# A score folded into the exponential, joined products, and a third convolution tile for ScalarE in every other slot

## The chip, the cores and the metric

The kernel runs on one core of a Trainium2 chip. The metric is the device time of one execution in microseconds. TensorE (PE) multiplies matrices, VectorE (DVE), ScalarE (ACT) and GpSimd (POOL) do elementwise work, SyncE (SP) only issues DMAs here.

## What is computed

```python
# layer 0, on 16 images of 128 channels and 32 x 32 pixels
out[n, co] = -sum_k |patch(x)[n, k] - w[co, k]|           # adder convolution, 128 x 9 terms, twice
out = relu(bn1(adder2d(x, w1))); out = bn2(adder2d(out, w2))
x = relu(out * sigmoid(fc2(relu(fc1(mean(out))))) + x)
# attention over the 1024 tokens of an image, each of 128 numbers, after a layer norm
h = tanh(q[:, :, None, :] + k[:, None, :, :] + bh)
e = einsum('bqkd,d->bqk', h, Wa) + ba
e = exp(e - max(e)) * mask          # mask: the three keys around each query
t = t + (e / (sum(e) + EPS)) @ t_normed
# spectral unit on the tokens, after a layer norm
U = causal convolution of u with 16 filters, and with their alternating twins
out = U_plus @ (s * M_plus) + U_minus @ (s * M_minus) + three recent tokens @ M_u,   t = t + out
```

The maximum in the softmax runs over all 1024 keys, so that the tanh of every pair of tokens is needed. The spectral unit has four lengths (1024, 512, 256 and 128 tokens), each with its own matrices, weighed and summed.

## The kernel before, in words

**Convolutions.** Each |x - w| is a relu pair: one tile of 128x1024 is made per tap and output channel, TensorE sums it over the input channels into the PSUM tensor `acc`. There are 32 units (16 images, two convolutions), each of 32 slots. In a slot, one output channel of each of four groups is made: a *quad* is four tiles, one per group, of 128x1024. The first three units (plan `FIRST`) have six quads a slot; the other 29 (plan `STEADY`) have five, with `base` the tap of each, `add` a second tap that VectorE adds to it, and `act` the groups whose tile ScalarE makes. In STEADY GpSimd makes all four tiles of quads 0 to 3 and two of quad 4 (L583: minimum and maximum in one tensor_scalar), ScalarE the other two of quad 4 (L719, a relu with bias), and VectorE adds the second tap to quads 0 to 3 (L948). The quads lie in a ring of five (`RING`): a maker waits until TensorE has consumed the quad five before. TensorE takes them strictly in order (L1086). Where ScalarE made the tile, the sign of the weight's part differs, so the setup (L824 to L833) corrects the bias by the sum of the weights, per channel.

**Attention, beside the convolutions.** Quads of tanh (L705, four tiles of 128x1024 each, two buffers) are made by ScalarE and summed by TensorE into `e_ps` (L1099). Four of them go into a slot, one behind each of the first four relu quads; 32 make one tile of 128 queries, so a tile ends every eight slots (at slots 8, 16, 24 and 0 of the next unit). There `score` (L858 to L875) runs on VectorE, behind its first quad of the slot: L861 takes the maximum out of `e_ps`, L871 the three diagonals, L873 takes off `ba` (128x1), L874 sums the diagonals (128x3), L875 subtracts the maximum and writes to `scores3` (128x3). TensorE may open `e_ps` again when L871 is done. When all eight tiles of an image are scored, `finish` takes the exponential (L648, 128x24) on ScalarE and VectorE and TensorE apply it. `post` is the gate, residual and layer norm of a finished convolution; its L908 clips 128x1024, its L920 is a reciprocal. At slot 16 TensorE does `linear` (L1108 to L1120). At the start of a unit ScalarE evicts the sums of the one before (L642 or L658), behind two tanh quads and its relu tiles, and TensorE can begin the new unit only then.

**Order of units.** After six units written out, a loop runs over pairs of units (`walk`): the second convolution of image i with `finish` of an older image, then the first of image i + 2 with `post`. Two units follow, and `solo`, in which two tiles of tanh run with no convolution.

**Tail.** `stage` runs the spectral unit image by image. Per image and filter (32 of them) TensorE does the filter sums of both parities (L1251, eight matmuls into `xps`), then the mixing of the filter before (L1261: for each parity four matmuls of 256, 128, 64 and 64 columns into `acc`, where parity p has bank p). Each fp32 matmul shows as two records. VectorE (L1018) and ScalarE (L781) copy the sums to `conv_out`. L1238 adds the three recent tokens, L1034 the residual. What is left of the tanh tiles is spread over the first images: three a filter in images with three tiles, two in those with two. In an image with tiles a tanh quad stands behind each of the two filter sums, and further ones behind the mixing.

## Time and profile before

| | |
|---|---|
| median of 3 runs (lowest, highest) | 25200.63 us (25164.54, 25267.71) |
| profiled execution, its own time | 25197.11 us |
| its span, first to last instruction | 25195.3 us |
| TensorE, busy | 21248.0 us (84%) |
| VectorE, busy | 21160.1 us (84%) |
| ScalarE, busy | 20756.4 us (82%) |
| GpSimd, busy | 19555.9 us (78%) |
| mean granted TensorE clock | 0.970 of 2.4 GHz |

Four engines show nearly the same share over the whole span, which mixes two parts: up to about 20620 us the convolutions with GpSimd at work, and behind it a tail in which GpSimd does nothing. So the shares are to be read by stretches. The units can be told apart by ScalarE's evictions: those of L642 stand at 2084.21, 12686.75 and 14007.62 us, that of the last unit (L658) at 20620.17.

### The profile page before, as it was taken

To read this page: it belongs to the slowest core of one execution; us is meant where nothing else is said; L and a number is where in the kernel's file an instruction comes from. 1 tells how busy PE (TensorE), PEld (TensorE's weight loads), DVE (VectorE), ACT (ScalarE), POOL (GpSimd) and SP (SyncE) were. 2 spreads that over 40 slices of the span, in tenths; PEclk is the share of its full clock that TensorE was granted. 3 is DMA by queue.
4 is the path that set the end of the run, shared out by engine and by line. 5 is a ranking of instruction groups with operands and counts; after the bars stand their busy time and mean duration, and the time that the engine had idled before them with its cause. 6 is when DMAs were issued, how large, how long until landed. Compare 5 with 4: busy or idle time off the path is not lost.

```text
span 25195.3 us, 439070 instructions
## 1 busy us (share of the span) xinstructions
PE 21248.0 (84%) x168474; PEld 7358.0 (29%) x168474; DVE 21160.1 (84%) x18089; ACT 20756.4 (82%) x20079; POOL 19555.9 (78%) x17886
## 2 busy tenths in 40 slices
PE   7778888888888888888888888888888879999999
PEld 1212222222222222222222222222222224457777
DVE  9999999999999999999999999999999981111111
ACT  8879999999999999999999999999999899960000
POOL 8999999999999999999999999999999960000000
PEclk9999999999999999999999999999999999999999
DMA  0000000000000000000000000000000000011111
GB/s 10 1 2 2 2 4 2 4 2 4 2 4 2 2 4 2 4 1 4 2 4 2 4 2 4 2 4 2 4 2 3 2 19 19 23 30 44 44 43 42
DMA packets 239941, 225.16 MB, mean 9 GB/s; under 512 B 145454, under 2 KB 163630, under 8 KB 237774
## 3 DMA queue, kind: packets, MB, share of 16 engines
q1 hardware_dynamic: 237422, 195.96, 3.0%
q8 instruction: 1390, 22.77, 0.4%
q14 instruction: 777, 6.37, 0.1%
q0 software_dynamic: 352, 0.07, 0.0%
HBM read 170.74 MB, written 16.86 MB: 7 GB/s over the span
## 4 chain that ended last, share of the span: by engine, by line
POOL 38%; DVE 29%; PE 18%; issue 12%; ACT 2%; POOLq 0%; DVEq 0%; DMA 0%; ACTq 0%; SPq 0%
POOL arena L583 38%; DVE arena L948 23%; PE xps L1251 9%; PE acc L1261 4%; DVE arena L875 4%; PE e_ps L1099 3%; PE acc L1086 2%; ACT arena L705 1%; DVE arena L861 1%; PE acc L1238 0%; DVE xps L920 0%; DVE arena L874 0%; POOLq L577 0%; PE xps L1207 0%; DVE arena L896 0%
## 5 line engine op out<-in xcount | busy, mean ns | idle before, releaser
L583 POOL TENSOR_SCALAR arena<-arena 128x1024 f32<-128x1024 f32 x17856 | 19541.6, 1125 | 1042.9 <-PE acc L1086 998.7
L948 DVE SCALAR_TENSOR_TENSOR arena<-xps,arena 128x992 f32<-128x992 f32 (+1 forms) x16000 | 18711.0, 1249 | 188.5 <-POOL arena L583 170.8
L705 ACT ACTIVATE arena<-arena 128x1024 f32 (+1 forms) x16384 | 17191.7, 1139 | 1677.3 <-PE e_ps L1099 1666.2
L1086 PE MATMUL acc<-arena 128*32 128x512 f32 x83456 | 10064.7, 609 | 3321.7 <-DVE arena L948 3310.1
L1099 PE MATMUL e_ps<-arena 128*32 128x512 f32 x65536 | 7910.7, 601 | 319.0 <-ACT arena L705 311.5
L1086 PEld LDWEIGHTS acc<-arena 128*32 128x32 f32 x83456 | 2418.0, 111 | 10551.8 <-DVE arena L948 6202.6
L1099 PEld LDWEIGHTS e_ps<-arena 128*32 128x32 f32 x65536 | 2036.2, 111 | 5352.6 <-issue 4216.4
L719 ACT ACTIVATE arena<-arena 128x1024 f32<-128x1024 f32 x3008 | 3258.6, 1142 | 238.1 <-PE acc L1086 238.0
L1018 DVE COPY arena<-xps 128x512 f32<-128x512 f32 x640 | 442.4, 691 | 3442.1 <-PE xps L1251 3441.8
L1251 PE MATMUL xps<-arena 128*128 128x512 f32 (+3 forms) x8192 | 2360.0, 438 | 19.7 <-issue 13.9
L781 ACT ACTIVATE arena<-xps 128x512 f32<-128x512 f32 x384 | 229.3, 597 | 2411.3 <-PE xps L1251 2411.3
L1251 PEld LDWEIGHTS xps<-arena 128*128 128x128 f32 x8192 | 1443.8, 190 | 1035.5 <-issue 700.4
L1261 PE MATMUL acc<-arena 128*128 128x64 f32 (+2 forms) x8192 | 1197.0, 300 | 0.0
L1261 PEld LDWEIGHTS acc<-arena 128*128 128x128 f32 x8192 | 1115.6, 191 | 160.9 <-issue 108.1
L875 DVE TENSOR_SCALAR arena<-arena 128x3 f32 (+1 forms) x128 | 963.5, 7527 | 16.5 <-DVE arena L874 8.4
L861 DVE TENSOR_SCALAR_CACHE_REDUCE arena<-e_ps,arena 128x1024 f32<-128x1024 f32 x128 | 163.2, 1275 | 89.1 <-PE e_ps L1099 89.1
L1047 PE MATMUL acc<-arena 128*128 128x512 bf16 x64 | 32.2, 606 | 234.5 <-ACT arena L658 115.6
L1108 PE MATMUL acc<-arena 128*128 128x512 f32 (+1 forms) x384 | 170.0, 592 | 0.0
L895 DVE TENSOR_TENSOR xps<-xps,arena 128x1024 f32<-128x1024 f32 x48 | 58.6, 1221 | 78.1 <-PE xps L1127 78.1
L982 DVE RECIPROCAL arena<-arena 128x1024 f32<-128x1024 f32 x17 | 111.2, 6544 | 5.6 <-ACT arena L765 5.6
L1238 PE MATMUL acc<-arena 128*128 128x64 f32 (+2 forms) x768 | 107.9, 300 | 0.0
L920 DVE RECIPROCAL xps<-arena 128x1024 f32<-128x1024 f32 x16 | 104.7, 6543 | 2.8 <-ACT arena L674 2.8
(137 smaller groups left out, 1804.6 us busy)
## 6 DMA issues: line engine op xcount, KB each, us to landing
arena<-padded_filters SPq DMA_DIRECT2D x512, 256.5 KB, 3.1
arena<-in_x SPq DMA_DIRECT2D x32, 512.0 KB, 5.6
arena<-tokens_after_attention SPq DMA_DIRECT2D x17, 512.0 KB, 4.5
arena<-arena SPq DMA_DIRECT2D x16, 512.0 KB, 5.4
tokens_after_attention<-arena SPq DMA_DIRECT2D x16, 512.0 KB, 4.7
out<-arena SPq DMA_DIRECT2D x16, 512.0 KB, 4.2
arena<-in_L_ffn_M_phi_plus SPq DMA_DIRECT2D x16, 256.0 KB, 2.9
arena<-in_L_ffn_M_phi_minus SPq DMA_DIRECT2D x16, 256.0 KB, 3.4
```

Source lines behind the costliest of these rows:

```text
L583: last = v.tensor_scalar(slot_tile(un, s, q, grp).rearrange("p (h w) -> p h w", h=H), tap_of(src, p.base[q]), BIG, nw[:, c, p.base[q], o:o ...
L705: last = nc.scalar.activation(tring[:, (r % TRING) * GROUPS + j, :], kT[:, bass.ds(at, HW)], ACT.Tanh, bias=qT[:, bass.ds(at + (tile * P + ...
L719: last = nc.scalar.activation(hw(slot_tile(un, s, q, grp)), tap_of(src, tap), ACT.Relu, bias=nact[:, c, ACT_TAPS.index(tap), o:o + 1])
L781: nc.scalar.activation(conv_out[:, n % 3, 1, :], xps[:, HALF:HW], ACT.Copy).then_inc(filt_copied[1], 1)
L861: s.did(v.tensor_scalar(ep, e_ps[:, :], col["ba"], None, ALU.add, ALU.max, accum_out=m_cur))
L875: s.link(dve, v.tensor_scalar(scores3[:, bass.ds(parity(img) * (TILES * 3) + 3 * k, 3)], e_cur, m_cur, None, ALU.subtract))
L948: last = v.scalar_tensor_tensor(here(t), there(xbuf(xk)), nw[:, c, tap, o:o + 1], here(t), ALU.max, ALU.add)
L1018: v.tensor_copy(conv_out[:, n % 3, par, :], xps[:, par * HALF:(par + 1) * HALF]).then_inc(filt_copied[par], 1)
L1086: last = mm(acc[ROWS * grp:ROWS * (grp + 1), k * BANK:(k + 1) * BANK], hot, slot_tile(un, s, q, grp)[:, k * BANK:(k + 1) * BANK], start=Fa ...
L1099: last = mm(e_ps[ROWS * j:ROWS * (j + 1), k * BANK:(k + 1) * BANK], hot, tring[:, (r % TRING) * GROUPS + j, k * BANK:(k + 1) * BANK], star ...
L1251: last = mm(xps[:, par * HALF + i * P:(par + 1) * HALF], u[:, src, i, :], f[:, lead:lead + HALF - i * P], start=(i == 0), stop=(i == TB - ...
L1261: last = mm(acc[:, par * HALF + lo:par * HALF + hi], mf[:, k, odd, r, :], conv_out[:, n % 3, par, lo:hi], start=False, stop=(n == NK - 1), ...
```

## The change

Five edits. `score` ends with L874's reduction, that writes to `scores3` itself, and with the maximum's step, which now writes ba - max to a column `minus_max` of its own; L875 is gone, and so are the two waits behind these steps. `finish` takes the exponential tile by tile (eight instructions of 128x3) with that column as bias. In every odd slot of the STEADY units ScalarE makes three tiles of quad 4 and GpSimd one (`odd`, `act_in`); the bias is corrected for these channels in the setup. In the tail, `acc` is laid out by position instead of by parity (bank k has positions 256 k to 256 k + 255 of both parities), so that a mixing matmul takes both parities at once, four of 512, 256, 128 and 128 columns a filter in place of eight; the final addition is made in two halves. The tanh tiles left for the tail are spread over six images (2, 2, 2, 2, 2, 1) in place of four (3, 3, 3, 2).

```diff
@@ -39,6 +39,11 @@
     add: tuple
+    odd: tuple = ()
+    def act_in(self, s, q):
+        return self.act[q] + (self.odd if s % 2 and self.act[q] else ())
@@ -59,7 +64,7 @@
-STEADY = Plan((0, 2, 5, 6, 8), ((), (), (), (), (0, 1)), (4, 1, 7, 3, None))
+STEADY = Plan((0, 2, 5, 6, 8), ((), (), (), (), (0, 1)), (4, 1, 7, 3, None), odd=(2,))
@@ -79,7 +84,7 @@
 TOEP = 4
-TAIL = 5
+TAIL = 7
@@ -170,8 +175,8 @@
         fc1T, fc2T = take(8), take(P)
-        colv = take(28)
-        scores3 = take(2 * TILES * 3)
+        colv = take(30)
+        scores3, minus_max = take(2 * TILES * 3), take(2 * TILES)
@@ -200,11 +205,11 @@
         row = small[0:1, 8:40].rearrange("p (a b) -> p a b", b=4)
-        m_cur, e_cur = small[:, 40:41], small[:, 41:44]
+        m_cur = small[:, 40:41]
...
             ["g1", "b1", "m1", "v1", "g2", "b2", "m2", "v2", "fc2b", "bh", "wa", "ba", "sc1", "bi1",
-             "sc2", "bi2", "sw", "fc1b", "tmp", "bi1f", "bi2f", "mf", "gate", "th", "all"])}
+             "sc2", "bi2", "sw", "fc1b", "tmp", "bi1f", "bi2f", "mf", "gate", "th", "all", "odd"])}
@@ -238,7 +243,7 @@
-        SCORE = 5
+        SCORE = 4
@@ -250,7 +255,7 @@
         CONSTS = 22
-        DVE_SETUP = 52
+        DVE_SETUP = 60
@@ -374,11 +379,13 @@
             n = n_img
-            image(0, [(n - 2, 5), (n - 2, 6), (n - 2, 7)], None)
-            image(1, [(n - 1, 0), (n - 1, 1), (n - 1, 2)], n - 2)
-            image(2, [(n - 1, 3), (n - 1, 4), (n - 1, 5)], None)
-            image(3, [(n - 1, 6), (n - 1, 7)], None)
-            image(4, [], n - 1)
+            image(0, [(n - 2, 5), (n - 2, 6)], None)
+            image(1, [(n - 2, 7), (n - 1, 0)], None)
+            image(2, [(n - 1, 1), (n - 1, 2)], n - 2)
+            image(3, [(n - 1, 3), (n - 1, 4)], None)
+            image(4, [(n - 1, 5), (n - 1, 6)], None)
+            image(5, [(n - 1, 7)], None)
+            image(6, [], n - 1)
@@ -577,7 +584,7 @@
                         for grp in range(GROUPS):
-                            if grp in p.act[q]:
+                            if grp in p.act_in(s, q):
@@ -644,8 +651,11 @@
                 act.sem_inc(act_turn, 1)
-                of_image = scores3[:, bass.ds(parity(img) * (TILES * 3), TILES * 3)].rearrange("p (t j) -> p t j", j=3)
-                nc.scalar.activation(expd[:, :, 0:3], of_image, ACT.Exp).then_inc(fin_act, 1)
+                at = parity(img)
+                for t in range(TILES):
+                    last = nc.scalar.activation(expd[:, t, 0:3], scores3[:, bass.ds(at * (TILES * 3) + 3 * t, 3)], ACT.Exp,
+                                                bias=minus_max[:, bass.ds(at * TILES + t, 1)])
+                last.then_inc(fin_act, 1)
@@ -714,7 +724,7 @@
                 act.wait_ge(ring_used, ring_free(un, s, q))
-                for grp in p.act[q]:
+                for grp in p.act_in(s, q):
@@ -828,6 +838,13 @@
                         s.link(dve, v.scalar_tensor_tensor(col["sw"][rows_, :], col["tmp"][rows_, :], 2.0, col["sw"][rows_, :], ALU.mult, ALU.add))
+                        for grp in p.odd:
+                            more = slice(ROWS * grp, ROWS * (grp + 1))
+                            s.link(dve, v.tensor_reduce(col["odd"][more, :], ident[more, ROWS * grp + 1:ROWS * (grp + 1):2], AX.X, ALU.add))
+                            s.link(dve, v.tensor_reduce(col["tmp"][more, :], w_raw[c][more, :].rearrange("p (i t) -> p i t", t=TAPS)[:, :, p.base[q]],
+                                                        AX.X, ALU.add))
+                            s.link(dve, v.tensor_tensor(col["tmp"][more, :], col["tmp"][more, :], col["odd"][more, :], ALU.mult))
+                            s.link(dve, v.scalar_tensor_tensor(col["sw"][more, :], col["tmp"][more, :], 2.0, col["sw"][more, :], ALU.mult, ALU.add))
@@ -870,9 +887,8 @@
                 s.link(dve, last)
-                s.link(dve, v.tensor_scalar(m_cur, m_cur, col["ba"], None, ALU.subtract))
-                s.link(dve, v.tensor_reduce(e_cur, prod, AX.X, ALU.add))
-                s.link(dve, v.tensor_scalar(scores3[:, bass.ds(parity(img) * (TILES * 3) + 3 * k, 3)], e_cur, m_cur, None, ALU.subtract))
+                s.did(v.tensor_scalar(minus_max[:, bass.ds(parity(img) * TILES + k, 1)], m_cur, col["ba"], -1.0, ALU.subtract, ALU.mult))
+                s.did(v.tensor_reduce(scores3[:, bass.ds(parity(img) * (TILES * 3) + 3 * k, 3)], prod, AX.X, ALU.add))
@@ -1031,8 +1047,11 @@
                 dve.wait_ge(out_stored, (b + 1) * 16)
-                v.tensor_tensor(result.rearrange("p (t a) -> p t a", a=2), residual.rearrange("p (t a) -> p t a", a=2),
-                                acc[:, :].rearrange("p (a t) -> p t a", a=2), ALU.add).then_inc(result_ready, 1)
+                for k in range(BANKS):
+                    mine = slice(k * BANK, (k + 1) * BANK)
+                    last = v.tensor_tensor(result[:, mine].rearrange("p (t a) -> p t a", a=2), residual[:, mine].rearrange("p (t a) -> p t a", a=2),
+                                           acc[:, mine].rearrange("p (a t) -> p t a", a=2), ALU.add)
+                last.then_inc(result_ready, 1)
@@ -1229,14 +1248,19 @@
+            def positions(lo, hi):
+                k = lo // (HALF // 2)
+                return acc[:, k * BANK:(k + 1) * BANK].rearrange("p (a t) -> p a t", a=2)[:, :, lo - k * HALF // 2:hi - k * HALF // 2]
...
                             for r, (lo, hi) in enumerate(SEGS):
-                                mm(acc[:, par * HALF + lo:par * HALF + hi], mu[:, tap, r, :], uT[:, src, 1 + lo - back:1 + hi - back],
-                                   start=(tap == 0 and r == 0), stop=False, skip_group_check=True)
+                                mm(positions(lo, hi)[:, par, :], mu[:, tap, r, :], uT[:, src, 1 + lo - back:1 + hi - back],
+                                   start=(par == 0 and tap == 0 and r < 2), stop=False, skip_group_check=True)
@@ -1256,10 +1280,9 @@
                         pe.wait_ge(filt_copied[par], b * NK + (n + 1))
-                    for par in range(2):
-                        for r, (lo, hi) in enumerate(SEGS):
-                            last = mm(acc[:, par * HALF + lo:par * HALF + hi], mf[:, k, odd, r, :], conv_out[:, n % 3, par, lo:hi],
-                                      start=False, stop=(n == NK - 1), skip_group_check=True)
+                    for r, (lo, hi) in enumerate(SEGS):
+                        last = mm(positions(lo, hi), mf[:, k, odd, r, :], conv_out[:, n % 3, :, lo:hi],
+                                  start=False, stop=(n == NK - 1), skip_group_check=True)
@@ -1269,7 +1292,7 @@
                     filter_sums(n, 1)
-                    if beside:
+                    if beside[1:]:
```

## Rows read from the trace of the kernel before

In rows of busy time by stretch (groups 3, 4 and 8) the columns are: the stretch, its length, busy time and number of instructions of PE, PEld, DVE, ACT and POOL, the granted TensorE clock, the DMA share and GB/s.

**Rows 1.** The page: the chain that ended last, shares by engine and line.

```profile
POOL arena L583 38%; DVE arena L948 23%; PE xps L1251 9%; PE acc L1261 4%; DVE arena L875 4%; PE e_ps L1099 3%; PE acc L1086 2%; ACT arena L705 1%; DVE arena L861 1%; PE acc L1238 0%; DVE xps L920 0%; DVE arena L874 0%; POOLq L577 0%; PE xps L1207 0%; DVE arena L896 0%
```

**Rows 2.** The page: costliest groups; busy us, mean ns, idle before and its releaser.

```profile
L583 POOL TENSOR_SCALAR arena<-arena 128x1024 f32<-128x1024 f32 x17856 | 19541.6, 1125 | 1042.9 <-PE acc L1086 998.7
L948 DVE SCALAR_TENSOR_TENSOR arena<-xps,arena 128x992 f32<-128x992 f32 (+1 forms) x16000 | 18711.0, 1249 | 188.5 <-POOL arena L583 170.8
L705 ACT ACTIVATE arena<-arena 128x1024 f32 (+1 forms) x16384 | 17191.7, 1139 | 1677.3 <-PE e_ps L1099 1666.2
...
L875 DVE TENSOR_SCALAR arena<-arena 128x3 f32 (+1 forms) x128 | 963.5, 7527 | 16.5 <-DVE arena L874 8.4
```

**Rows 3.** Busy time by stretch: units 4 to 31, and one pair.

```profile
2084.21:20620.17 18535.96, 15238.09 (x130768) 4105.19 (x130768) 18337.73 (x15329) 16993.16 (x16327) 17631.88 (x16116) 0.96 0.01 3
...
12686.75:14007.62 1320.87, 1089.14 (x9344) 293.34 (x9344) 1307.72 (x1097) 1215.16 (x1169) 1260.57 (x1153) 0.97 0.01 3
```

**Rows 4.** Busy time of two neighbouring stretches of eight slots.

```profile
12853.91:13007.34 153.43, 131.23 (x1149) 35.89 (x1146) 152.47 (x135) 149.02 (x144) 150.25 (x138) 1.00 0.01 2
13007.34:13172.68 165.34, 140.47 (x1190) 36.45 (x1193) 163.17 (x135) 149.46 (x145) 157.39 (x145) 0.97 0.00 1
```

**Rows 5.** VectorE by line (duration ns min/median/max), and one of the timeline.

```profile
L873 DVE TENSOR_SCALAR arena<-arena x128: 211/214/216, 1766.4 to 22530.6; 128x1 f32<-128x1 f32 x128
...
L875 DVE TENSOR_SCALAR arena<-arena x128: 228/7734/11151, 1767.3 to 22531.4; 128x3 f32 x96, 128x3 f32<-128x3 f32 x32
...
L908 DVE TENSOR_SCALAR arena<-arena x16: 695/1666/12417, 1482.2 to 20774.2; - x12, 128x1024 f32<-128x1024 f32 x4
...
13007.34 11.03 DVE L875 TENSOR_SCALAR arena<-arena 128x3 f32 x1
```

**Rows 6.** GpSimd's timeline: start, length, in brackets idle time before.

```profile
13694.48 157.45 POOL L583 TENSOR_SCALAR arena<-arena 128x1024 f32<-128x1024 f32 x144 [7.72 <-PE acc L1086]
```

**Rows 7.** ScalarE: the pair's waits (total, times, longest), then its timeline.

```profile
ACT arena L705 <- PE e_ps L1099: 105.2, 36, 14.7
...
12694.62 4.27 ACT L705 ACTIVATE arena<-arena 128x1024 f32 x4 [6.69 <-PE e_ps L1099]
...
12703.40 0.20 ACT L648 ACTIVATE arena<-arena 128x24 f32 x1
...
12991.09 16.73 ACT L705 ACTIVATE arena<-arena 128x1024 f32 x16
13007.72 2.18 ACT L719 ACTIVATE arena<-arena 128x1024 f32<-128x1024 f32 x2
13015.14 4.26 ACT L705 ACTIVATE arena<-arena 128x1024 f32 x4 [5.24 <-PE e_ps L1099]
...
13194.65 6.35 ACT L705 ACTIVATE arena<-arena 128x1024 f32 x6 [14.66 <-PE e_ps L1099]
```

**Rows 8.** The tail: TensorE's timeline, images with three, two and no tiles, L1034.

```profile
24121.50 2.31 PE L1261 MATMUL acc<-arena 128*128 128x256 f32 x16
24123.65 4.53 PE L1251 MATMUL xps<-arena 128*128 128x512 f32 x16
24128.02 2.31 PE L1261 MATMUL acc<-arena 128*128 128x256 f32 x16
...
21327.83:21755.55 427.72, 421.70 (x2678) 215.69 (x2678) 74.83 (x102) 407.02 (x390) 0.00 (x0) 1.00 0.08 24
22181.19:22533.22 352.03, 351.89 (x2117) 194.77 (x2118) 64.37 (x87) 267.54 (x253) 0.00 (x0) 1.00 0.09 28
23861.99:24083.29 221.30, 219.77 (x1088) 162.82 (x1088) 36.55 (x41) 21.00 (x34) 0.00 (x0) 1.00 0.15 44
...
L1034 DVE TENSOR_TENSOR arena<-arena,acc 128x1024 f32<-128x1024 f32 x16 | 19.5, 1220 | 37.0 <-PE acc L1261 37.0
```

**Rows 9.** The setup on VectorE: two linked steps in a row, then the next.

```profile
53.51 0.38 DVE L828 TENSOR_REDUCE arena<-arena 128x1 f32<-128x128 f32 x1
...
54.11 0.38 DVE L828 TENSOR_REDUCE arena<-arena 128x1 f32<-128x128 f32 x1
```

## The prediction

> **What bounds the kernel now.** I read the chain that ended last first, then the costliest groups, then the time from one unit to the next, then one unit by stretches of eight slots (in which one attention tile of 32 tanh quads is made), and last the tail. The chain [rows 1] lies mostly on GpSimd's L583 and VectorE's L948, with TensorE's L1251 and L1261 for the tail, and it has one odd entry: 4% on L875, a VectorE instruction on three numbers a row. The groups [rows 2] show it: 128 of them, 963.5 us, 7.5 us each. Its neighbour L873, one number a row, takes 0.21 us every time, while L875 takes from 0.23 to 11.15 [rows 5].
>
> Where do these 7.5 us lie? Units 4 to 31, the steady part with tanh, take 18535.96 us, so 1324.0 us for each of 14 pairs, and a pair out of the middle 1320.87 [rows 3]. In it VectorE is busy 1307.72 us, GpSimd 1260.57, ScalarE 1215.16, so VectorE sets the pace, lock-ups included. Two neighbouring stretches of eight slots tell it [rows 4]: the one that opens with an L875 of 0.51 us lasts 153.43 us with VectorE busy 152.47; the next, that opens with one of 11.03 us [rows 5], lasts 165.34, with VectorE busy 163.17 and GpSimd 157.39. GpSimd's own row [rows 6] has 144 tiles in 157.45 us behind an idle time of 7.72. So L875 waits until GpSimd has filled the ring and stops; then both start again. I take it that the two engines exclude each other here, and that 128x3 from SBUF to SBUF falls under that where 128x1 does not.
>
> The Trainium skill says (SBUF — State Buffer, Who interferes with whom) that a tensor_scalar in a two-port mode and GpSimd take a shared port pair in turn, "for the whole instruction". The trace agrees that there is a lock, but the wait is ten tiles of GpSimd long, not one. By the page's wording alone removing L875 would be worth about one tile each, 128 x 1.1 = 140 us, an estimate.
>
> **The change part by part.** (1) *Score.* L875 goes and its subtraction moves into the bias of ScalarE's exponential; L874's reduction writes the scores itself, and L873 writes its 128x1 result, negated, to a column chosen by the image. Price of the L873 form: 0.21 us as now [rows 5], taken as unchanged by the new address; upper bound the 11 us that L875 pays. VectorE needs about 152.0 us for eight plain slots (152.47 less 0.51) [rows 4].
>
> (2) *Third tile.* With L875 alone gone, GpSimd's 144 tiles x 1.0934 = 157.45 us [rows 6] would set the stretch. Four of them go to ScalarE: 140 x 1.0934 = 153.1. ScalarE's tile costs (13007.72 - 12991.09)/16 = 1.0394 us [rows 7], so its stretch is (128 + 16 + 4) x 1.0394 = 153.8 us. All three are now within 2 us (152.0, 153.1, 153.8); ScalarE is last in plain stretches, and it also carries the evictions and the layer norm steps. Per pair: 1215.16 [rows 3] + 32 x 1.0394 = 1248.4.
>
> (3) *Exponential in eight parts.* One L648 takes 0.20 us [rows 7]; seven more per pair add 1.4 us on ScalarE: 1249.8.
>
> (4) *Waits that stay on ScalarE.* Of the 105.2 us for which its tanh waits for TensorE in the pair [rows 7], five are 10 to 15 us long and each follows an L875 (the 14.66 us one is shown); they go, some 60 us. Two kinds are no child of L875: at each unit's start TensorE can't begin until ScalarE has evicted the sums, and ScalarE then waits 6.69 us; at slot 16 TensorE does the linear products first, and ScalarE waits 5.24 us. Twice each in a pair: 23.9 us, and now on the bounding engine, so in full: 1273.7. Of the remaining 21 us or so of short waits, in stretches where VectorE does its extra steps (boxes, layer norm, the products of a finished image), I keep 4, because with the three engines this near each other a burst on one is not wholly absorbed by a ring of five quads. A pair: 1277.7, between 1263 (busy time and the unit starts alone) and 1309 (first rival). VectorE's L908, 128x1024 from SBUF to SBUF, takes 1.67 us in the median, but up to 12.42 [rows 5]: it meets the same lock. Gain: 14 x (1324.0 - 1277.7) = 648 us.
>
> (5) *Joined products.* In a plain image of the tail TensorE does 16 records of L1251's filter sums in 4.37 us and 16 of L1261's mixing in 2.15 [rows 8]. The sums have 2 x 2 x (512 + 384 + 256 + 128) = 5120 columns: 0.854 ns a column. The mixing has 2048, which at that rate is 1.75 us; the other 0.40 is what its eight 64-column records cost above their columns. Joined, each record has both parities: 8 records of 512, 256, 128 and 128 columns, 2048 as before and none short. So 1.75 us, 0.40 less, x 32 = 12.9 us an image, x 16 = 206. The bounds: nothing saved, if reading and writing in two runs costs what the short ones did; not below the column rate. TensorE is busy 219.77 of 221.30 us in such an image [rows 8], so it counts in full.
>
> (6) *Tiles spread over seven images.* Images took 427.72 us with three tiles, 352.03 with two, 221.30 with none [rows 8]; 65.4 us a tile where there are two, 68.8 where there are three (three tiles are 12.5 us of tanh per filter on ScalarE, so both engines bind). Before: 3 x 427.72 + 352.03 + 12 x 221.30 = 4291. After, without the joining: 5 x 352.03 + 286.7 + 10 x 221.30 = 4260. Together with (5): 4054, a gain of 237.
>
> (7) *Small ones.* The final addition becomes two per image; at worst each costs a whole L1034, 1.22 us [rows 8], 20 us in all if nothing hid it; but TensorE has the next image's two filter sums to do meanwhile (it waits for the result only ahead of L1238), so 0, with that cover gone 20. The setup gets eight linked steps on the path of all engines; a pair of such steps takes 54.11 - 53.51 = 0.60 us [rows 9], so 2.4 us. The three first units are untouched.
>
> **Sum**, against the profiled execution's own time 25197.1 (its span 25195.3 and 1.8 around it; the median of the runs is 25200.6, practically the same): 25197 - 648 - 237 + 2 = 24314, I say 24310, 3.5% less.
>
> **Rivals.** *A, the two engines alternate.* In an even slot GpSimd makes 18 tiles, 19.68 us; in an odd one ScalarE makes 19, 19.75. If the ring and the two tanh buffers don't carry half a microsecond from slot to slot, a slot takes 19.72 instead of 19.23: 64 x 0.49 = 31 us a pair, 14 x 31 = 439: 24745. For it: three tight rates. Against it: before, VectorE kept 99% with GpSimd at 19.68 in every slot, behind a stretch of 153.43. *B, joined products save nothing*: 24310 + 206 = 24515. *C, L908 meets a GpSimd that is never stopped by L875*: 12.42 instead of 1.67 us in each pair, 14 x 10.75 = 150: 24460. *D, the lock moves on* to the new L873, or whatever stands there: only the tail is gained, 24960. Against it: 128 times 0.21. [...] *E, slower:* ScalarE's 105.2 us of waits in a pair stay as they are although L875 is gone, because they come from TensorE's strict order of relu and tanh quads. ScalarE then sets 1249.8 + 105.2 = 1355 us a pair; 14 x 31 = 434 lost against 237 gained: 25394. It is slower than before as soon as over 91 us of the 105 stay. Against it: the five long waits stand right behind L875.
>
> **How the numbers follow.** My forecast 0.50 (its own range 24110 to 24490), A 0.15, B 0.10, C 0.10, D 0.04, something cheaper than the lower end 0.04, a mixture of D and E that ends within 0.5% 0.03, E 0.04. A change under 0.5%, 126 us, can't be told from none here. Faster 0.93, same 0.03, slower 0.04. The range 24100 to 24750 takes in the forecast, A at its edge, B and C.
>
> **What would show it.** The time from one unit's eviction to the one after the next: 1264 to 1290 us if right, 1309 for A, 1321 for D. ScalarE busy about 98% of a pair, idle behind TensorE some 25 us. L874's and L873's successors 0.55 and 0.21 us at every place. L583 at 17392 and L719's form at 3472 instructions. In the tail, a plain image at 208 us and 8 mixing records in 1.75 us (B: 221). I am wrong if VectorE or GpSimd, not ScalarE, has no idle time left in plain stretches, or if L908 takes 9 us or more.

## The result and the profile after

The changed kernel takes 24282.25 us (median of 3 runs, 24278.28 to 24284.15) against 25200.63 before: ratio 0.9631, 95% interval 0.9599 to 0.9664. The forecast was 24310. The profiled execution has a span of 24276.2 us, 919 us less than before, at a granted clock of 0.968 (0.970 before).

The page of the changed kernel, its chain by engine and line and its costliest groups; they answer to [rows 1] and [rows 2] (L590 was L583, L964 was L948, L715 was L705, L1275 and L1284 were L1251 and L1261):

```profile
PE xps L1275 9%; ACT arena L715 4%; PE acc L1284 4%; PE e_ps L1118 3%; DVE arena L964 1%; ACT arena L729 0%; PE acc L1262 0%; DVE arena L998 0%; PE xps L1226 0%; PE acc L1105 0%; DVE arena L999 0%; PE xps L1243 0%; PE xps L1146 0%; PE acc L1127 0%; DVE arena L924 0%
...
L590 POOL TENSOR_SCALAR arena<-arena 128x1024 f32<-128x1024 f32 x17392 | 19037.6, 1125 | 882.1 <-PE acc L1105 831.4
L964 DVE SCALAR_TENSOR_TENSOR arena<-xps,arena 128x992 f32<-128x992 f32 (+1 forms) x16000 | 18697.8, 1248 | 66.9 <-POOL arena L590 62.2
L715 ACT ACTIVATE arena<-arena 128x1024 f32 (+1 forms) x16384 | 17191.3, 1141 | 831.4 <-PE e_ps L1118 820.1
```

The chain by line adds up to under a quarter of the span and says little of the units this time; what tells is that ScalarE's idle time before its tanh tiles, nearly all of it behind TensorE, has halved (1677.3 to 831.4 us) and that VectorE hardly waits for GpSimd's tiles any more.

Busy time by stretch (columns as in [rows 3]): units 4 to 31, one pair of units, then three images of the tail with two, one and no tiles, which answer to [rows 3] and [rows 8]:

```profile
2086.20:19962.68 17876.48, 15301.37 (x130656) 4227.48 (x130768) 17417.71 (x15213) 17454.78 (x16867) 17140.09 (x15662) 0.96 0.01 3
12296.18:13572.80 1276.62, 1092.98 (x9336) 302.52 (x9344) 1244.81 (x1089) 1247.64 (x1208) 1225.72 (x1120) 0.96 0.01 3
...
21262.85:21599.93 337.08, 336.92 (x1859) 165.67 (x1861) 63.50 (x84) 275.54 (x261) 0.00 (x0) 1.00 0.10 29
21937.01:22209.87 272.86, 271.14 (x1345) 149.86 (x1346) 61.01 (x80) 132.95 (x125) 0.00 (x0) 1.00 0.13 35
23449.42:23655.03 205.61, 204.97 (x833) 133.98 (x832) 36.58 (x42) 21.00 (x34) 0.00 (x0) 1.00 0.16 46
```

A pair of units takes 17876.48 / 14 = 1276.9 us in place of 1324.0: 659.5 us gained. From the last unit's end to the end of the span it is 24276.2 - 19962.7 = 4313.5 us in place of 25195.3 - 20620.2 = 4575.1: 261.6 us gained. The start is 2.0 us later (2086.20 against 2084.21). That is the whole difference: 659.5 + 261.6 - 2.0 = 919.1.

In the pair ScalarE is now the busiest, 1247.64 us, but VectorE is only 3 us behind it, so the pair has to be read by stretches as well. From one score (L878) to the next, here for slots 24 to 32 of a unit, then for slots 0 to 8 of the unit with `post` and of the next one, with `finish`:

```profile
12771.12:12927.95 156.83, 133.70 (x1157) 35.38 (x1154) 151.77 (x133) 156.30 (x151) 153.15 (x141) 0.97 0.03 5
12927.95:13096.21 168.26, 144.92 (x1187) 39.33 (x1184) 166.12 (x142) 160.92 (x157) 153.77 (x141) 0.94 0.00 1
13566.36:13734.78 168.42, 142.23 (x1219) 41.91 (x1212) 167.50 (x145) 159.47 (x161) 155.00 (x143) 0.95 0.01 5
```

In the first ScalarE has 0.5 us idle and VectorE 5.1. In the other two it is VectorE that has nearly none left (2.1 and 0.9 us) and ScalarE 7.3 and 9.0. In the other six stretches of a pair together, ScalarE is idle for 12.7 us, GpSimd for 22.9 and VectorE for 29.0 (means of eleven pairs). So ScalarE sets the pace in six of the eight, and VectorE in the two that open a unit, where it has the steps of `post` and `finish` besides its tiles. One of these steps has become longer: the product of the exponentials with the reciprocal of their sum (L906 here, L890 before, 128x24, two SBUF tensors) takes 5.80 us in the median where it took 0.56. Over the images that end beside GpSimd that is some 70 us.

```profile
L890 DVE TENSOR_TENSOR arena<-arena x16: 182/558/570, 3444.1 to 22547.4; 128x24 f32<-128x24 f32 x16
...
L906 DVE TENSOR_TENSOR arena<-arena x16: 183/5802/7372, 3389.6 to 22224.5; 128x24 f32<-128x24 f32 x16
```

The waits of the same pair (total, times, longest), then ScalarE's timeline at a unit's start and at slot 16, which answer to [rows 7]:

```profile
POOL arena L590 <- PE acc L1105: 50.6, 28, 7.1
ACT arena L715 <- PE e_ps L1118: 28.2, 12, 6.8
DVE arena L878 <- PE e_ps L1118: 26.3, 6, 6.0
```

```profile
12304.17 8.43 ACT L715 ACTIVATE arena<-arena 128x1024 f32 x8 [6.80 <-PE e_ps L1118]
...
12624.40 16.75 ACT L715 ACTIVATE arena<-arena 128x1024 f32 x16 [3.82 <-PE e_ps L1118]
```

1247.6 + 28.2 is 1275.8 of 1276.6 us: ScalarE has no other idle time. That alone doesn't make it the bound, for any engine's busy and idle time add up to the pair. In the plain stretches VectorE now waits at the score (L878) for the tile of tanh to be summed. The remaining steps of the score, by line (duration ns min/median/max), and the clip of `post`; they answer to [rows 5]:

```profile
L890 DVE TENSOR_SCALAR arena<-arena x128: 212/214/217, 1766.5 to 22208.2; 128x1 f32 x96, 128x1 f32<-128x1 f32 x32
...
L891 DVE TENSOR_REDUCE arena<-arena x128: 542/549/558, 1766.6 to 22208.3; 128x384 f32 x96, 128x3 f32<-128x384 f32 x32
...
L924 DVE TENSOR_SCALAR arena<-arena x16: 693/716/11325, 1484.3 to 20118.0; - x12, 128x1024 f32<-128x1024 f32 x4
```

### The profile page after: what moved, and what is told of

Its sections match the earlier page's. It is cut to its first block and busy times, and to the rows that moved or that the text cites. A ratio compares the mean times of both kernels' runs of the same rounds, so it can differ in the third digit from the quotient of the medians.

```text
span 24276.2 us, 430385 instructions
## 1 busy us (share of the span) xinstructions
PE 21084.9 (87%) x164247; PEld 7020.9 (29%) x164378; DVE 20278.2 (84%) x18049; ACT 21217.7 (87%) x20595; POOL 19051.9 (78%) x17422
## 5 line engine op out<-in xcount | busy, mean ns | idle before, releaser
L590 POOL TENSOR_SCALAR arena<-arena 128x1024 f32<-128x1024 f32 x17392 | 19037.6, 1125 | 882.1 <-PE acc L1105 831.4
L964 DVE SCALAR_TENSOR_TENSOR arena<-xps,arena 128x992 f32<-128x992 f32 (+1 forms) x16000 | 18697.8, 1248 | 66.9 <-POOL arena L590 62.2
L715 ACT ACTIVATE arena<-arena 128x1024 f32 (+1 forms) x16384 | 17191.3, 1141 | 831.4 <-PE e_ps L1118 820.1
L1118 PE MATMUL e_ps<-arena 128*32 128x512 f32 x65536 | 8219.3, 621 | 1621.5 <-ACT arena L715 1612.1
L1105 PEld LDWEIGHTS acc<-arena 128*32 128x32 f32 x83456 | 2595.0, 112 | 8258.0 <-issue 5409.6
L1118 PEld LDWEIGHTS e_ps<-arena 128*32 128x32 f32 x65536 | 1987.1, 112 | 6908.3 <-issue 3864.5
L729 ACT ACTIVATE arena<-arena 128x1024 f32<-128x1024 f32 x3472 | 3746.3, 1144 | 238.8 <-PE acc L1105 238.8
L1034 DVE COPY arena<-xps 128x512 f32<-128x512 f32 x704 | 486.4, 692 | 3179.5 <-PE xps L1275 3179.3
L1275 PE MATMUL xps<-arena 128*128 128x512 f32 (+3 forms) x8192 | 2346.7, 435 | 8.7 <-DVE arena L1034 7.4
L1275 PEld LDWEIGHTS xps<-arena 128*128 128x128 f32 x8192 | 1447.0, 189 | 1009.5 <-issue 670.8
L1284 PE MATMUL acc<-arena 128*128 128x128 f32 (+2 forms) x4096 | 986.9, 382 | 0.0
L1284 PEld LDWEIGHTS acc<-arena 128*128 128x128 f32 x4096 | 651.7, 189 | 406.8 <-issue 377.4
L878 DVE TENSOR_SCALAR_CACHE_REDUCE arena<-e_ps,arena 128x1024 f32<-128x1024 f32 x128 | 164.0, 1281 | 454.6 <-PE e_ps L1118 454.6
L1262 PE MATMUL acc<-arena 128*128 128x64 f32 (+2 forms) x768 | 108.0, 300 | 0.0
L1262 PEld LDWEIGHTS acc<-arena 128*128 128x128 f32 x768 | 101.9, 191 | 9.3 <-issue 4.2
```

The lines of the kernel that those rows point to most:

```text
L590: last = v.tensor_scalar(slot_tile(un, s, q, grp).rearrange("p (h w) -> p h w", h=H), tap_of(src, p.base[q]), BIG, nw[:, c, p.base[q], o:o ...
L715: last = nc.scalar.activation(tring[:, (r % TRING) * GROUPS + j, :], kT[:, bass.ds(at, HW)], ACT.Tanh, bias=qT[:, bass.ds(at + (tile * P + ...
L729: last = nc.scalar.activation(hw(slot_tile(un, s, q, grp)), tap_of(src, tap), ACT.Relu, bias=nact[:, c, ACT_TAPS.index(tap), o:o + 1])
L964: last = v.scalar_tensor_tensor(here(t), there(xbuf(xk)), nw[:, c, tap, o:o + 1], here(t), ALU.max, ALU.add)
L1034: v.tensor_copy(conv_out[:, n % 3, par, :], xps[:, par * HALF:(par + 1) * HALF]).then_inc(filt_copied[par], 1)
L1105: last = mm(acc[ROWS * grp:ROWS * (grp + 1), k * BANK:(k + 1) * BANK], hot, slot_tile(un, s, q, grp)[:, k * BANK:(k + 1) * BANK], start=Fa ...
```

## The experiments

My theory before the runs: L875 locked VectorE and GpSimd against each other; with it gone ScalarE bounds the units, by its work and by fixed waits at a unit's start and at slot 16; the tail's gain is the shorter mixing. Rivals: the wait belongs to the place and not to the form; the third tile is what paid; the spread of the tiles made the tail's gain; the three engines, so near each other, bound together, so that nothing is to be had from ScalarE alone. "A pair" is the mean of units 4 to 31 unless a stretch is named. Where no range is given, a time is that of one execution; those of the kernel before lie between 25164.54 and 25267.71 us, so a difference of 60 us says little by itself and is read from the stretches.

The table has the runs on the units, in us: means over the same eleven pairs, from one score to another. "Six" are the six stretches of a pair without `post` and `finish`, together. "Clip" is the 128x1024 step of `post` (L908, later L924), "product" the 128x24 step of `finish` (L890, later L906).

| kernel | six | with `post` | with `finish` | clip | product |
|---|---|---|---|---|---|
| before | 980.3 | 174.5 | 170.1 | 1.6 | 0.6 |
| lock alone | 940.6 | 176.8 | 168.6 | 9.7 | 5.2 |
| third tile alone | 965.6 | 170.3 | 170.1 | 1.4 | 4.4 |
| changed | 940.2 | 168.2 | 168.6 | 1.0 | 6.0 |
| changed, without the third tile | 938.1 | 172.7 | 171.0 | 6.8 | 8.4 |
| changed, three of eight | 929.3 | 170.2 | 170.2 | 1.3 | 7.6 |
| early eviction | 941.1 | 167.5 | 163.2 | 1.6 | 0.6 |
| and split products | 937.6 | 167.5 | 163.2 | 1.6 | 0.6 |
| and three of eight | 928.5 | 168.1 | 163.2 | 2.2 | 0.6 |
| and two of eight | 925.0 | 173.6 | 171.3 | 7.7 | 8.7 |

In all of them VectorE has at most 3.6 us idle in the stretch with `post` and at most 1.1 in that with `finish`. A clip without a wait takes 0.7 us.

**The lock alone.** The kernel before with

```diff
-                s.link(dve, v.tensor_scalar(scores3[:, bass.ds(parity(img) * (TILES * 3) + 3 * k, 3)], e_cur, m_cur, None, ALU.subtract))
+                for j in range(3):
+                    last = v.tensor_scalar(scores3[:, bass.ds(parity(img) * (TILES * 3) + (3 * k + j), 1)], e_cur[:, j:j + 1], m_cur, None, ALU.subtract)
+                s.link(dve, last)
```

> The kernel before, where only L875, one subtraction of 128x3, is written as three of 128x1. Lock theory (128x3 from SBUF to SBUF has to exclude GpSimd, 128x1 does not): each of the three takes about 0.2 us, nothing waits 11 us, and a plain stretch of eight slots falls from 165.3 us to GpSimd's 157.5 (144 tiles of 1.0934), a pair of units from 1321 to some 1290, the whole to about 24765 us (24650 to 24850). Rival (the wait belongs to this place in the program, whatever stands there): the first of the three waits up to 11 us and the time stays at 25200.

Measured 24665.13 us, beside 25214.86 for the kernel before: 550 us gained by writing the same subtraction as three. The line of the three (L876 here), and the busy time of one pair:

```profile
L876 DVE TENSOR_SCALAR arena<-arena x384: 202/214/218, 1769.0 to 21995.5; 128x1 f32 x144, 128x1 f32<-128x1 f32 x48
```

```profile
13002.57:14295.19 1292.62, 1087.19 (x9336) 293.33 (x9344) 1265.90 (x1113) 1216.06 (x1169) 1262.21 (x1153) 0.98 0.01 3
```

None of 384 waits, at the same place. The rival falls: it was the form. GpSimd has no idle time in four of the eight stretches of a pair (1285.5 us in the mean). In the stretch with `post` VectorE sets the pace, and there another instruction now waits, the clip, that took 1.67 us in the kernel before:

```profile
L910 DVE TENSOR_SCALAR arena<-arena x16: 694/9701/12550, 1482.8 to 20237.2; - x12, 128x1024 f32<-128x1024 f32 x4
```

Taking L875 away alone shortens the six stretches by as much as the whole change does (940.6 and 940.2 us in the table), but the clip takes 8 us of it back.

**The third tile, without and alone.** The changed kernel with the tile back on GpSimd, and the kernel before with that part alone:

```diff
-STEADY = Plan((0, 2, 5, 6, 8), ((), (), (), (), (0, 1)), (4, 1, 7, 3, None), odd=(2,))
+STEADY = Plan((0, 2, 5, 6, 8), ((), (), (), (), (0, 1)), (4, 1, 7, 3, None))
-        DVE_SETUP = 60
+        DVE_SETUP = 52
```

> The changed kernel with GpSimd making both last tiles of quad 4 in every slot again. My theory: GpSimd sets the pace with 157.5 us a stretch in place of ScalarE's 154, so a pair takes about 1290 us in place of 1276.6 and the whole about 24470 us, with GpSimd's idle time near none in plain stretches. Rival (ScalarE's load is what matters, and the third tile only added to it): at or below 24282 us.

> The kernel before with the third tile of ScalarE alone; L875 stays. If L875 waits until GpSimd has filled the ring, a stretch lasts GpSimd's 153.1 us and its 7.7 us idle, 160.8 in place of 165.3, as long as the wait gets shorter with it: about 24850 us (24740 to 25000). If VectorE's wait stays at 11 us, the stretch stays at 152 + 11 to 13 and the time at 25150 to 25200. Rival (the parts add up, each as in the changed kernel): the difference that the third tile makes there, about 190 us, here too: 25010.

Measured 24339.65 us without the tile, only 57 more than the changed kernel and not 190; and 24926.83 with the tile alone, 288 less than the 25214.86 beside it. A pair without the tile, and its clip and product:

```profile
12961.81:14244.88 1283.07, 1081.52 (x9336) 294.48 (x9344) 1256.78 (x1089) 1218.85 (x1176) 1262.36 (x1153) 0.98 0.01 3
```

```profile
L906 DVE TENSOR_TENSOR arena<-arena x16: 183/5792/12095, 3393.0 to 22286.0; 128x24 f32<-128x24 f32 x16
...
L924 DVE TENSOR_SCALAR arena<-arena x16: 693/10743/12554, 1479.9 to 20177.9; - x12, 128x1024 f32<-128x1024 f32 x4
```

With the tile alone, the price of the lock at L875 (L886 here) fell by itself. Its line and a pair:

```profile
L886 DVE TENSOR_SCALAR arena<-arena x128: 228/2000/7324, 1766.0 to 22262.1; 128x3 f32 x96, 128x3 f32<-128x3 f32 x32
```

```profile
13176.46:14483.78 1307.32, 1107.85 (x9336) 306.16 (x9344) 1273.54 (x1097) 1246.72 (x1201) 1225.86 (x1120) 0.94 0.01 3
```

With fewer tiles GpSimd comes to its stop sooner, and the median wait is 2.0 us and not 7.7. So the parts overlap: in the units they gain 14 x (1324.0 - 1285.5) = 539 and 14 x (1324.0 - 1304.7) = 270 us alone, and 659 together. A pair without the tile takes 1281.4 us, 4.5 more than with it. By the table none of that lies in the six stretches: there GpSimd is the bound without the tile (2.3 us idle) and ScalarE with it (12.7), and the six take 938.1 and 940.2 us. What differs are the two stretches in which VectorE sets the pace: with GpSimd fuller, the clip and the product wait longer. So the third tile paid through the lock and not by unloading GpSimd.

**Which forms wait.** The changed kernel, behind L891, with one of these for each tile, `scr` and `ep` being scratch (first run; in the second the forms stand at other tiles):

```diff
+                if k == 1: v.tensor_scalar(scr[:, 0:1], ep[:, 0:1], col["ba"], None, ALU.subtract)
+                elif k == 2: v.tensor_scalar(scr[:, 0:2], ep[:, 0:2], col["ba"], None, ALU.subtract)
+                elif k == 3: v.tensor_scalar(scr[:, 0:3], ep[:, 0:3], col["ba"], None, ALU.subtract)
+                elif k == 4: v.tensor_tensor(scr[:, 0:3], ep[:, 0:3], ident[:, 0:3], ALU.subtract)
+                elif k == 5: v.tensor_copy(scr[:, 0:3], ep[:, 0:3])
+                elif k == 6: v.scalar_tensor_tensor(scr[:, 0:3], ep[:, 0:3], col["ba"], ident[:, 0:3], ALU.subtract, ALU.add)
```

> The changed kernel with one more VectorE instruction at the end of the score of tiles 1 to 6, a different form for each, whose result nobody uses: tile 1 tensor_scalar 128x1, 2 tensor_scalar 128x2, 3 tensor_scalar 128x3, 4 tensor_tensor 128x3, 5 copy 128x3, 6 scalar_tensor_tensor 128x3, all from SBUF to SBUF. My theory: 128x1 takes 0.2 us; 128x2 and 128x3 tensor_scalar and the copy wait, up to 11 us; the forms with two SBUF tensors (4 and 6) wait at most one tile of GpSimd, 1.1 us. Three of eight tiles with a wait: about 24282 + 16 x 3 x 5 = 24520 us (24300 to 24650). Rival (the lock is held for one instruction only, and what made L875 long was something else): every form under 1.5 us, 24300.

> The same as the run with one more VectorE instruction per score, with the forms at other tiles, since two of the tiles (2 and 6) end at a unit's last slot where GpSimd is about to stop anyway. Tiles 2, 4 and 6: tensor_scalar 128x3; 5: tensor_scalar 128x2; 3: tensor_tensor 128x3; 1: scalar_tensor_tensor 128x3. If the wait goes by the form and by when GpSimd stops: 128x3 at tile 4 takes 5 to 8 us, at tiles 2 and 6 only 1 and 3 us; 128x2 at tile 5 takes 7.5 us as the copy did there; tensor_tensor at tile 3 under 0.6 us; scalar_tensor_tensor at tile 1 under 0.6 us. If 128x2 is really exempt, 0.2 to 1.0 us at tile 5.

Measured 24514.2 and 24569.59 us. The first time is near the 24520 expected although the waits are spread otherwise than I had them: tile 6 waits and tile 2 hardly does. The added lines of the first run, tiles 1 to 6, then of the second (L894 tiles 2, 4, 6; L896 tile 5; L898 tile 3; L900 tile 1):

```profile
L894 DVE TENSOR_SCALAR arena<-arena x16: 203/204/206, 1928.1 to 21333.4; 128x1 f32<-128x1 f32 x16
...
L896 DVE TENSOR_SCALAR arena<-arena x16: 218/999/1006, 2084.9 to 21497.2; 128x2 f32<-128x2 f32 x16
...
L898 DVE TENSOR_SCALAR arena<-arena x16: 219/5115/7548, 2246.3 to 21670.6; 128x3 f32<-128x3 f32 x16
...
L900 DVE TENSOR_TENSOR arena<-arena x16: 151/379/479, 2410.3 to 21834.4; 128x3 f32<-128x3 f32 x16
...
L902 DVE COPY arena<-arena x16: 157/7545/7716, 2568.1 to 22007.7; 128x3 f32<-128x3 f32 x16
...
L904 DVE SCALAR_TENSOR_TENSOR arena<-arena x16: 213/3152/3178, 2733.6 to 22171.5; 128x3 f32<-128x3 f32 x16
```

```profile
L894 DVE TENSOR_SCALAR arena<-arena x48: 219/1015/3287, 2094.1 to 22226.8; 128x3 f32<-128x3 f32 x48
...
L896 DVE TENSOR_SCALAR arena<-arena x16: 221/7650/7828, 2577.1 to 22063.0; 128x2 f32<-128x2 f32 x16
...
L898 DVE TENSOR_TENSOR arena<-arena x16: 150/5155/7675, 2255.4 to 21725.8; 128x3 f32<-128x3 f32 x16
...
L900 DVE SCALAR_TENSOR_TENSOR arena<-arena x16: 211/355/7892, 1928.3 to 21388.6; 128x3 f32<-128x3 f32 x16
```

The first run alone would mislead: it looks as if tensor_tensor hardly waits (0.38 us) and 128x2 little (1.0). Moved to another tile, tensor_tensor takes 5.16 us in the median and 128x2 takes 7.65. At tile 3 it is 5.1 us whatever the form, at tile 5 7.5 to 7.7, at tile 4 0.4 in the first run and 0.4 to 0.5 or 2.7 in the second. So the place decides how long, and among these forms the form decides only whether: all with two or more numbers a row wait, those with two SBUF tensors too (there my expectation was wrong), and 128x1 and the reduction don't. Of 128x1 the row at tile 1 would show little, for there the other form mostly takes 0.35 us; that it doesn't wait at any tile is shown by the 384 of the first experiment. When the wait ends can be read from the timelines of the first run (start, length; VectorE, then GpSimd):

```profile
12595.95 5.11 DVE L898 TENSOR_SCALAR arena<-arena 128x3 f32<-128x3 f32 x1
```

```profile
12576.98 24.05 POOL L590 TENSOR_SCALAR arena<-arena 128x1024 f32<-128x1024 f32 x22 [1.67 <-PE acc L1118]
12609.62 30.62 POOL L590 TENSOR_SCALAR arena<-arena 128x1024 f32<-128x1024 f32 x28 [8.59 <-PE acc L1118]
```

VectorE's end, 12595.95 + 5.11 = 12601.06, is 0.03 us from the end of GpSimd's uninterrupted run, 12576.98 + 24.05 = 12601.03, and GpSimd then stands still for 8.59. At this line all 14 that ran beside GpSimd end so. Of the L875 in the kernel before, 27 end so too, and 83 one tile (1.05 to 1.07 us) ahead of the run's end. At tile 4 of the first run it ends two tiles ahead.

**The products apart again, and the old spread.** The changed kernel with the mixing and the layout of the sums by parity and the final addition in one piece, and, in another run, with the tiles of the tail 3, 3, 3, 2:

```diff
-                    for r, (lo, hi) in enumerate(SEGS):
-                        last = mm(positions(lo, hi), mf[:, k, odd, r, :], conv_out[:, n % 3, :, lo:hi],
+                    for par in range(2):
+                      for r, (lo, hi) in enumerate(SEGS):
+                        last = mm(acc[:, par * HALF + lo:par * HALF + hi], mf[:, k, odd, r, :], conv_out[:, n % 3, par, lo:hi],
```

> The changed kernel with the mixing products of the two parities apart again and the sums laid out by parity. My theory: a plain image takes 221 us in place of 205.6, the mixing 2.15 us a filter in place of 1.74, nothing else moves: 24282 + 16 x 15 = 24520 us. Rival (the images got shorter by the new spread of the tanh tiles or the two half additions): under 24400.

> The changed kernel with the tail's tanh tiles spread 3, 3, 3, 2 again. With three tiles ScalarE's 12.5 us of tanh per filter is the longer one now that the mixing is shorter, so such an image takes about 415 to 420 us, against 337 for two and 205.6 for none: 3 x 417 + 337 + 12 x 205.6 = 4055 against 5 x 337 + 273 + 10 x 205.6 = 4014: 24282 + 41 = 24323 us. Rival (the spread is worth nothing, since TensorE is busy anyway): 24282.

Measured 24522.08 us (240 more: the joining is worth that, together with the halved addition) and 24340.93 (59 more, 41 expected). TensorE's timeline in a plain image of the changed kernel (it answers to [rows 8]), and a plain image with the products apart:

```profile
23464.46 1.90 PE L1284 MATMUL acc<-arena 128*128 128x512 f32 x8
23466.20 4.48 PE L1275 MATMUL xps<-arena 128*128 128x512 f32 x16
23470.52 1.90 PE L1284 MATMUL acc<-arena 128*128 128x512 f32 x8
```

```profile
23186.07:23407.37 221.30, 219.77 (x1088) 162.66 (x1088) 36.60 (x41) 21.00 (x34) 0.00 (x0) 1.00 0.15 43
```

The mixing takes 1.74 us and the sums 4.32, where they took 2.15 and 4.37. In the old spread an image with three tiles takes 412.52 us, with ScalarE busy 404.43, and a plain one late in the tail 207.91:

```profile
23710.19:23918.10 207.91, 205.24 (x832) 134.04 (x832) 36.67 (x41) 21.03 (x34) 0.00 (x0) 1.00 0.16 46
...
21084.71:21497.23 412.52, 405.12 (x2374) 181.61 (x2374) 65.92 (x89) 404.43 (x389) 0.00 (x0) 1.00 0.08 24
```

Of the 59 us, 56 lie in the tail. The images with tiles give 29 of them (this one took 412.52 us, where I had expected 415 to 420). The other 27 come from ten plain images, which take 208.3 us in the mean in this run and 205.6 in the changed kernel, with the same work in them; why they do is open.

**ScalarE's fixed waits.** The changed kernel with the eviction behind the first tanh quad of a unit, then also with the linear products in three parts:

```diff
+                        early = plan(un) is STEADY
+                        if s == 0 and m == 0 and early:
+                            emptied(hooks)
                         if m in (1, 2, 3)[:len(mine)]:
                             relu_quad(un, s, mine[m - 1], src, c)
-                            if s == 0 and m == 1:
+                            if s == 0 and m == 1 and not early:
                                 emptied(hooks)
...
-                        if s == BOX_AT and q == 0:
-                            linear(un, int(kind == "c2"))
+                        if s == BOX_AT and q in (1, 2, 3):
+                            linear(un, int(kind == "c2"), q - 1)
```

> The changed kernel with the sums of the last unit evicted behind the first tanh quad of a unit, ahead of the second and of the relu tiles. If ScalarE bounds the units and its 6.8 us of waiting at each unit's start are on the path, they go, and the time falls by 28 x 6.8 = 190 us less what comes in its place: 24120 us (24090 to 24200). Rival (the units are bound by VectorE or GpSimd as much, both within 2 us a stretch): they take over and less than 60 us is gained. Second rival: ScalarE now waits in front of the eviction for TensorE to end the unit, as long as before: 24282.

> As the run before, and TensorE's linear products at slot 16 in three parts between the quads of the slot. ScalarE's 3.8 us of waiting there go too: 28 x 3.8 = 107 us less than the run before if ScalarE bounds, 24015 us. Rival (GpSimd and VectorE, with 153.1 and 152.0 us a stretch against ScalarE's 153.8, take over): no more than 30 us.

Measured 24206.29 us (ratio to before 0.9610, 0.9594 to 0.9626) and 24149.63 (0.9585, 0.9569 to 0.9601). Each gains, 76 and 57 us, and neither what its waits add up to, 190 and 107. A pair of the first:

```profile
12880.75:14148.92 1268.17, 1089.09 (x9344) 299.16 (x9344) 1240.63 (x1089) 1247.70 (x1207) 1226.06 (x1121) 0.97 0.01 3
```

```profile
ACT arena L715 <- PE e_ps L1121: 18.1, 13, 4.2
...
L909 DVE TENSOR_TENSOR arena<-arena x16: 183/561/573, 3376.6 to 22150.0; 128x24 f32<-128x24 f32 x16
```

Over all pairs the mean is 1272.2 us for the first and 1268.7 for the second, against 1276.9. In the first, the two waits of 6.8 us at the unit starts are gone, and other waits of up to 4.2 stand elsewhere: 28.2 fell to 18.1, not to 14.6. But the table shows that they are not what paid. The six stretches are no shorter (941.1 against 940.2 us), and the stretch with `post` lost 0.7: ScalarE's wait stood where VectorE sets the pace. What shrank is the stretch with `finish`, by 5.4 us, because the product (L909 here) is back at 0.56 us. The likely reason, argued and not shown, is that the earlier eviction moved it to a place where it doesn't wait. (Of the 76 us 66 are the pairs', 8 an earlier start of unit 4: 2078.07 us.) The split products do shorten stretches in which ScalarE sets the pace: the six fall by another 3.5 us.

**How many third tiles.** The kernel with both edits above, with the third tile in three of eight slots, and in two; and the changed kernel, nothing else touched, in three (the correction of the bias in the setup follows the slots):

```diff
-        return self.act[q] + (self.odd if s % 2 and self.act[q] else ())
+        return self.act[q] + (self.odd if s % 8 in (1, 3, 5) and self.act[q] else ())
```

> The kernel with the early eviction and the split linear products, with ScalarE's third tile in three of eight slots in place of four: a pair has 8 tiles less on ScalarE (8 x 1.04 = 8.3 us) and 8 more on GpSimd (8.7 us). There ScalarE is busy 1248.5 of 1269.6 us and GpSimd 1225.4. If ScalarE still bounds, a pair falls by 8 us and the whole by some 110 us to 24040. Rival (they bound one another through TensorE's order, and GpSimd at 1234 us with its own waits of 44 us would need 1278): no gain or up to 100 us slower, 24150 to 24250.

> The kernel with the early eviction and the split linear products, with ScalarE's third tile in two of eight slots. Against three of eight (24032 us; ScalarE busy 1243, GpSimd 1237 of 1262 us), GpSimd gets 8.7 us more a pair and ScalarE 8.3 less. If the busier of the two sets the pace, GpSimd does now with some 1245 us and its 20 to 25 us of waits: 1268 us a pair in place of 1259.8, 24150 us. Rival (ScalarE's load alone counts, GpSimd's is absorbed): 8 us a pair less, 23920.

> The changed kernel, nothing else touched, with the third tile in three of eight slots. A pair was 1276.9 us with four of eight and 1281.4 with none. If ScalarE bounds the changed kernel (busy 1247.6, waits 28), a pair loses 8.3 us as long as GpSimd (busy 1225.7 + 8.7, waits 51) has room: about 1269 us, 24170. Rival (GpSimd's 50 us of waits are as fixed as ScalarE's): 1278 or more, 24280 to 24310.

Measured 24032.09 us (24026.43 to 24034.6; ratio to before 0.9532, 0.9516 to 0.9548), 24164.59 and 24174.69, against 24040, 24150 and 24170 expected. A pair falls from 1268.7 to 1259.8 us as ScalarE loses 8.3 us of work, all of it in the six stretches (937.6 to 928.5), and rises to 1269.3 with two of eight. The 24150 was expected for a reason that holds in part only: GpSimd does become the bound of the six stretches with two of eight (2.4 us idle), but they get shorter still, 925.0. What grows are the stretches with `post` and `finish`, by 5.5 and 8.1 us, where VectorE sets the pace and the clip and the product wait again, 7.5 and 8.7 us in the median. The same stretch of 1262 us of the kernels with three and with two of eight; from the one to the other VectorE's busy time grows by 5.5 us, its waits at the lock included, and ScalarE's waits grow from 17.0 to 33.0 us:

```profile
11000.00:12262.00 1262.00, 1088.87 (x9364) 300.33 (x9368) 1242.94 (x1091) 1243.16 (x1202) 1236.64 (x1132) 0.98 0.01 3
```

```profile
ACT arena L715 <- PE e_ps L1121: 17.0, 23, 2.8
```

```profile
11000.00:12262.00 1262.00, 1074.36 (x9304) 293.22 (x9308) 1248.47 (x1089) 1227.16 (x1187) 1238.71 (x1131) 0.98 0.01 3
```

```profile
ACT arena L715 <- PE e_ps L1121: 33.0, 21, 11.1
...
L909 DVE TENSOR_TENSOR arena<-arena x16: 183/8732/8819, 3374.4 to 22111.0; 128x24 f32<-128x24 f32 x16
...
L927 DVE TENSOR_SCALAR arena<-arena x16: 693/7474/11476, 1487.6 to 20004.6; - x12, 128x1024 f32<-128x1024 f32 x4
```

Of the changed kernel, 8 tiles a pair moved off ScalarE would give 14 x 8 x 1.04 = 116 us by their own price, and 24282 - 24175 = 107 were measured. That they agree is chance in part: the six stretches give 10.9 us a pair, and the other two, in one of which the product takes 7.6 us and not 6.0, take 3.6 back. Three of eight is the best of the splits tried, and with the two edits it makes the fastest kernel of this study. Whether two of eight would be better with a clip and a product that can't wait was not run.

## Why the prediction was right, point by point

The total fell in the range because its largest cause, L875, was right and because the sum for a pair came out right. Behind that sum the mechanism is right in part, and the rest is luck.

- **What bounds before**: shown by the three single subtractions, 550 us. That GpSimd bounds plain stretches with L875 gone and no tile moved holds too (no idle time in four of eight). But the step that reckoned by plain stretches, 157.45 us against ScalarE's 153.8, over-priced the third tile: 8 x 3.65 = 29 us a pair, where the run without the tile showed 4.5, and these not in the plain stretches. There ScalarE's waits come on top of its work, and four stretches of slots 16 to 32 take 157.8 us in the mean with the tile and 157.7 without.
- **(1) Score**: L873's form took 0.21 us at all 128 places, as taken. Rival D is out for the score. But the lock did move on in part, to an instruction that the prediction doesn't name: the product of `finish`, from 0.56 to 5.80 us.
- **(2) to (4) A pair**: 1277.7 forecast, 1276.9 measured. The forecast has ScalarE as the bound of the whole pair, with the waits at the unit starts in full. Shown is that it sets the pace in six of eight stretches, and that the two with these waits are VectorE's. The one with `finish` was 5.4 us shorter in the run in which the product didn't wait. That ScalarE's idle time came to the sum all the same is luck: with the waits at the starts taken away the six stretches and that with `post` hardly moved. ScalarE's work 1249.8 forecast, 1247.64 found; its waits 27.9 forecast, 28.2 found, made up a little differently (6.80 and 3.82 where I had 6.69 and 5.24). Each of the eight exponentials took 0.28 us (median of L656) and not the 0.20 of the one before, but they overlap: the eight stand in 1.59 us, so the 1.4 us of step (3) are right.
- **Rival A** (31 us a pair for engines that alternate) is out: in the six stretches ScalarE is idle for 12.7 us in all, most of it at slot 16 and in one row of short waits. **Rival C** didn't come in the changed kernel: L924 took 0.72 us in the median, less than L908's 1.67, though 9.72 and 11.33 at two of 16 places, as before. Its mechanism is real: the clip took 9.7 us in the median with L875 gone alone, 10.7 without the third tile and 7.5 with two of eight. That it spared the changed kernel was not foreseen, and why it did at these places is open. **Rival E**: the long waits went with L875, 105.2 to 28.2 us.
- **(5) Mixing**: 1.75 us forecast, 1.74 measured; rival B is out. What I missed is that the filter sums beside it got 0.05 us shorter too, 1.6 us an image; a plain image is 205.6 and not 208.4 us, and the rest of these 2.8 is not accounted for.
- **(6) Spread**: 337.08 and 272.86 us for two tiles and one, forecast 339.1 and 273.8. The sum for (6) came to 31 us (4291 - 4260); in its own run the images with tiles gave 29, and the plain images another 27 that are open.
- **(7)**: the units start 2.0 us later, forecast 2.4. In the run of the lock alone, whose setup is the old one, they start at 2086.07 us, so that the 2 us can't be told from chance.
- **The total**: the sum was 24314, the profiled execution took 24276.2 and 2.1 around it, 24278. Of the 36 us, 25 are the tail's (261.6 gained, 237 forecast) and 11 the 0.8 us a pair.

## What to carry to other kernels

A three-element instruction can be the most expensive of a kernel: look at the mean of a group against its shape, and at the spread of its durations, before counting work. When engines run beside one another, cut a period of the loop into stretches and find in each the engine that has no idle time left: taking a wait from another one pays nothing there, however long it is. When one instruction that locks is gone, look at all others that could, after every further change, for whether they wait goes by their place. A total that comes out as forecast doesn't show that the time went where the forecast had it. An experiment on forms of an instruction has to change their places as well, or it measures the place.

## What the runs showed of the hardware

- On VectorE, beside a GpSimd that works without pause (here tensor_scalar, SBUF to SBUF), these forms wait, all from SBUF to SBUF: tensor_scalar of 128x2, 128x3 and 128x1024, copy 128x3, tensor_tensor 128x3 and 128x24 and scalar_tensor_tensor 128x3 with two SBUF tensors. Up to 11.15 us for L875 in the kernel before, up to 12.10 for the product in the kernel without the third tile. tensor_scalar 128x1 (0.20 to 0.22 us in all places) and the reductions (0.55) do not, nor do L948 and L861, that read PSUM.
- The long waits are mostly not for the tile that runs but until GpSimd pauses: their end and the end of GpSimd's run agree within 0.03 us, or are one tile apart. The Trainium skill (SBUF — State Buffer, Who interferes with whom) has the lock last one instruction, and says that an instruction with two SBUF inputs contends as well. The second the runs bear out (5.16 us for tensor_tensor at tile 3), the first not, with one exception: L908 took 1.67 us in the middle of a GpSimd run, which is its own 0.70 and about one tile. The wait goes the other way too: in the changed kernel nine of the clips took 0.69 to 0.73 us, and the tile that GpSimd made meanwhile took 1.62 to 1.66 in place of 1.12. What makes GpSimd yield there, and at tile 4 (0.4 us), is open; no run was made on it.
- TensorE reads and writes two runs of columns in one matmul at no extra cost: 8 records in 1.74 us for 2048 columns, the rate of its long ones.
